# The end of a four-layer decoder: the maximum, its spread and the last sum arranged anew

**Profiler page.** One profiled execution on the slowest core, in us unless ns is written; L12 is line 12 of the kernel. 1 busy time (PEld: TensorE's weight loads), 2 busy tenths in 40 slices (PEclk: granted clock), 3 DMA queues, 4 the chain that ended last, 5 costly groups with the idle time before them and its releaser, 6 DMA issues.

```text
span 390.1 us, 7290 instructions
## 1 busy us (share of the span) xinstructions
PE 323.3 (83%) x2531; PEld 260.5 (67%) x2531; DVE 237.9 (61%) x736; ACT 150.9 (39%) x343; POOL 158.1 (41%) x183
## 2 busy tenths in 40 slices
PE   4969489997786999999999899789799989982633
PEld 3544336876685899999995477669576679961213
DVE  4573756997576155553357999764233234679876
ACT  3514227877312223232411687712054430330361
POOL 3349331333302477767314233340537752434002
PEclk9997959999998899999999999758699999997556
DMA  7990000000121777777240000000021212000001
GB/s 264 428 386 2 0 0 2 1 3 3 44 66 54 243 226 233 232 239 222 96 124 2 0 2 2 2 29 29 27 24 53 54 37 69 0 2 1 0 0 54
DMA packets 17991, 31.69 MB, mean 81 GB/s; under 512 B 2402, under 2 KB 9572, under 8 KB 17316
## 3 DMA queue, kind: packets, MB, share of 16 engines
q1 hardware_dynamic: 15524, 26.24, 19.9%
q0 software_dynamic: 2432, 4.99, 4.9%
HBM read 26.63 MB, written 4.59 MB: 80 GB/s over the span
## 4 chain that ended last, share of the span: by engine, by line
PE 48%; DVE 29%; issue 10%; POOL 5%; DMA 4%; ACT 4%; DVEq 0%; POOLq 0%; ACTq 0%; SPq 0%
PE bank L501 41%; DVE arena L1283 6%; DVE mx L1392 5%; PE bank L524 3%; POOL result_rows L449 2%; DVE stats L1289 2%; POOL arena L434 2%; DMA arena<-token_rows,row_from 2%; DVE y L1306 2%; PE bank L695 1%; DVE hmx L1759 1%; DVE x L1413 1%; PE bank L824 1%; ACT arena L1116 1%; DMA pack_a_sb<-pack_a 1%
## 5 line engine op out<-in xcount | busy, mean ns | idle before, releaser
L501 PE MATMUL bank<-pack_a_sb 128*128 128x128 f32 x420 | 57.0, 294 | 7.5 <-DMA pack_a_sb<-pack_a 4.2
L501 PEld LDWEIGHTS bank<-pack_a_sb 128*128 128x128 f32 x420 | 54.1, 208 | 8.2 <-DMA pack_a_sb<-pack_a 4.2
L1283 DVE TENSOR_TENSOR arena<-arena,bank 128x512 f32<-128x512 f32 (+1 forms) x38 | 23.6, 620 | 55.8 <-PE bank L501 54.9
L434 POOL DMA_INDIRECT arena<-token_rows,row_from x38 | 37.1, 977 | 40.5 <-DVE row_from L1527 29.5
L413 POOL TENSOR_TENSOR arena<-arena 128x512 f16<-128x512 f32 (+1 forms) x32 | 28.6, 916 | 60.3 <-ACT arena L1131 60.3
L449 POOL DMA_INDIRECT result_rows<-arena,row_to x38 | 37.6, 990 | 33.8 <-DVE arena L1555 28.4
L501 PE MATMUL bank<-kblk,arena 128*128 128x385 f32 (+3 forms) x112 | 40.0, 494 | 1.4 <-ACT arena L1100 0.9
L1182 ACT ACTIVATE arena<-bank 128x512 f32<-128x512 f32 (+1 forms) x38 | 20.7, 545 | 47.9 <-PE bank L501 47.9
L501 PE MATMUL bank<-d_sb,arena 128*128 (+1 forms) x274 | 37.2, 276 | 1.8 <-DVE arena L1555 1.8
L1033 ACT ACTIVATE yT<-bank 128x512 f32<-128x512 f32 x16 | 9.6, 598 | 67.8 <-PE bank L524 67.8
L501 PEld LDWEIGHTS bank<-d_sb,arena 128*128 128x128 f32 (+1 forms) x274 | 33.6, 192 | 2.7 <-issue 2.7
(11 more groups left out here) (267 smaller groups left out, 602.0 us busy)
## 6 DMA issues: line engine op xcount, KB each, us to landing
g_ring<-gate SPq DMA_DIRECT2D x23, 256.0 KB
u_ring<-up SPq DMA_DIRECT2D x23, 256.0 KB
d_sb<-down SPq DMA_DIRECT2D x1, 2048.0 KB, 14.5
d_sb<-down SPq DMA_DIRECT2D x1, 1536.0 KB, 23.0
token_rows<-y SPq DMA_DIRECT2D x6, 256.0 KB, 2.2
g_sb<-gate SPq DMA_DIRECT2D x1, 1408.0 KB, 17.1
u_sb<-up SPq DMA_DIRECT2D x1, 1408.0 KB, 19.8
pack_d_sb<-pack_d SPq DMA_DIRECT2D x1, 1175.0 KB, 9.2
```

The source lines that it names most:

```text
L434: pool.indirect_dma_start(xsl[:, s % XR, :], None, token_rows[k], row_of(row_from, s))\
L501: return pe.matmul(o, lhsT=l, rhs=r, start=start, stop=stop, skip_group_check=True)
L1283: return dve.tensor_tensor(o, a, b, op)
```

**Starting point.**

| what | us |
|---|---|
| median of three runs | 391.8 |
| the profiled execution's own time | 391.95 |
| its span in the profile | 390.1 |
| VectorE: `x` of the last norm, second batch | 357.81 to 358.96 |
| VectorE: `y` and maxima | 360.27 to 363.94 |
| ScalarE: eight hidden blocks, L1242 | 368.13, 5.47 long |
| VectorE: eight maxima of them, L1759 | 369.33, 4.99 long |
| ScalarE: eight roundings, L1248 | 376.95, 5.01 long |
| VectorE: last addition ends | 387.42 |
| TensorE's granted clock, 325 to 355 | 1.00 |
| 355 to 357 | 0.58 |
| 358.96 to 386 | 0.50 |

**Computes.**

```python
s  = max(max(y), 1e-8) / 255            # y = layernorm(x), over all tokens
yq = clip(round(y / s), 0, 255) * s
h  = relu(yq @ w1q.T + round(b1 / (s * sw1)) * (s * sw1))
s2 = max(max(h), 1e-8) / 255            # over all tokens and 512 hidden columns
hq = clip(round(h / s2), 0, 255) * s2
e  = hq @ w2q.T + round(b2 / (s2 * sw2)) * (s2 * sw2)
out = x + tanh(g_ffn[3]) * e
```

**Change tried.** The last norm is applied by ScalarE with a scale and a bias, while VectorE takes the maximum of `x` by tile and normalises the eight maxima. `spread_max` is one product that lays all 128 maxima on every partition, and a reduction. Ratios of bias and weight scale are made in the first mixture, so that reciprocals fall away at the end. The row of scales is spread with broadcast columns instead of two diagonals. VectorE does one of ScalarE's eight roundings. POOL takes the last addition of the first batch. The second product runs over the hidden chunks in the outer loop. The dense bias goes ahead of the attention product, in place of six fillers. Fillers are put between the steps of the last block: 50, 12 and 10 around the first maximum, 24 before the second spread, 5 behind it and 2 behind each chunk.

```diff
         gmr = sb("gmr", [P, 4])
+        ratio = sb("ratio", [P, 6])
         sx = sb("sx", [P, 12])
...
         hmx = sb("hmx", [P, 8])
+        xtop = sb("xtop", [P, NT])
         e3 = region([P, NT, D])
-        rowd = region([P, 2, P])
         rowb = region([P, 2, P])
...
             for b in range(B):
-                sp.wait_ge(sem("x_done"), 7 * B + b + 1)
+                sp.wait_ge(sem(f"final{b}"), 1)
                 sp.dma_start(out[b].rearrange("(t p) d -> p t d", p=P),
...
                     rstds(rsq[:, TPB * b:TPB * b + TPB], mvq[:, TPB * b:TPB * b + TPB, 1], eps6, "q3_rstd")
+                    if k == 1:
+                        norm(7, (b,))
                 if k == 0:
...
                     gated_bias(6, "beta", 3)
-            norm(7)
...
                     .then_inc(sem("biased"), 1)
+            pool.wait_ge(sem("biased"), 1)
+            pool.wait_ge(sem("e3m"), 1)
+            pool.tensor_tensor(xs[8][:, 0:TPB, :], e3[:, 0:TPB, :], xb[:, 0:TPB, :], ALU.add)\
+                .then_inc(sem("final0"), 1)
...
                     ins.then_inc(sem("q3T_ps"), 1)
-                    keep_warm(6, 7)
+                    mm(bank[1 + b][:, :], ones[0:1, :], along(row("db")[0:1, :], TPB), stop=False)
                     pe.wait_ge(sem("q3T"), b + 1)
...
                 def dense(b):
-                    mm(bank[1 + b][:, :], ones[0:1, :], along(row("db")[0:1, :], TPB), stop=False)
                     pe.wait_ge(sem("a3T"), b + 1)
...
                 pe.wait_ge(sem("gm"), n + 1)
-                pe.transpose(bank[7][0:1, 0:P], gm[:, n:n + 1], ident).then_inc(sem("gmT_ps"), 1)
-                pe.wait_ge(sem("gmr"), n + 1)
-                mm(bank[7][:, P:P + 1], ones[0:1, :], gmr[0:1, n:n + 1]).then_inc(sem("gmb_ps"), 1)
+                mm(bank[7][:, 0:P], gm[:, n:n + 1].to_broadcast([P, P]), ident).then_inc(sem("gmb_ps"), 1)
...
             def ffn3():
+                keep_warm(50, 5)
+                norm_T(7, (0,))
+                keep_warm(12, 5)
                 spread_max(0)
+                norm_T(7, (1,))
+                keep_warm(10, 5)
                 pe.wait_ge(sem("fqT"), 1)
...
                         mm(bank[1 + c][:, :], f1qT[:, c, :], yqb[:, b, :]).then_inc(sem("h3_ps"), 1)
+                keep_warm(24, 5)
                 spread_max(1)
-                for n in range(2):
-                    pe.wait_ge(sem("rowd"), n + 1)
-                    mm(bank[0][:, n * P:n * P + P], ones, rowd[:, n, :]).then_inc(sem("rowb_ps"), 1)
-                for b in range(B):
-                    for t in range(TPB):
-                        for c in range(4):
-                            pe.wait_ge(sem("h3b"), 4 * b + c + 1)
+                keep_warm(5, 2)
+                pe.wait_ge(sem("rowc"), 1)
+                for j in range(2):
+                    ins = mm(bank[0][:, j * P:j * P + P], sx[:, 9 + j:10 + j].to_broadcast([P, P]), ident)
+                ins.then_inc(sem("rowb_ps"), 1)
+                for b in range(B):
+                    for n, c in enumerate((3, 0, 1, 2) if b == 0 else range(4)):
+                        pe.wait_ge(sem("h3b"), 4 * b + n + 1)
+                        for t in range(TPB):
                             ins = mm(bank[5 + b][:, t * P:t * P + P], h3b[:, c, b, t * P:t * P + P],
-                                     f2qT[:, c, :], start=c == 0, stop=c == 3)
+                                     f2qT[:, c, :], start=n == 0 and t == 0, stop=n == 3 and t == TPB - 1)
+                        keep_warm(2, 2)
                     ins.then_inc(sem("e3_ps"), 1)
...
             att3()
-            norm_T(7)
             ffn3()
...
                     act.activation(a3T[:, b, :], bank[3 + b][:, :], ACT.Copy).then_inc(sem("a3T"), 1)
+                for b in range(B):
+                    act.wait_ge(sem("nmr"), B + b + 1)
+                    for t in range(TPB):
+                        i = TPB * b + t
+                        act.activation(y[:, i, :], xs[7][:, i, :], ACT.Identity, bias=nmr[:, i:i + 1],
+                                       scale=rstd[:, i:i + 1]).then_inc(sem("y"), 1)
+                    norm_T(7, (b,))
...
                     for c in range(4):
-                        act.activation(h3[:, c, b, :], h3[:, c, b, :], ACT.Copy, bias=ROUND, scale=sx[:, 6:7])\
-                            .then_inc(sem("h3r"), 1)
+                        if b == 0 and c == 2:
+                            act.wait_ge(sem("rowb_ps"), 1)
+                            act.activation(rowb[:, :, :].rearrange("p n d -> p (n d)"), bank[0][:, 0:2 * P], ACT.Copy)\
+                                .then_inc(sem("rowb"), 1)
+                        if b == 1 or c < 3:
+                            act.activation(h3[:, c, b, :], h3[:, c, b, :], ACT.Copy, bias=ROUND, scale=sx[:, 6:7])\
+                                .then_inc(sem("h3r"), 1)
...
             att3()
-            norm_T(7)
             ffn3()
...
                     link(dve.reciprocal(isw[:, :], sw[:, :]))
+                    tt(ratio[:, 0:4], w("fb1"), isw[:, 0:4], ALU.mult)
+                    tt(ratio[:, 4:5], w("fb2"), isw[:, 4:5], ALU.mult)
+                    link(tt(ratio[:, 5:6], sw[:, 4:5], tg[:, 7:8], ALU.mult))
                 elif part == 3:
...
                 a3_of(1)
+                def negated(b):
+                    dve.wait_ge(sem("ln_rstd"), 7 * B + b + 1)
+                    dve.scalar_tensor_tensor(nmr[:, tiles(b)], mv[:, tiles(b), 0], -1.0, rstd[:, tiles(b)],
+                                             ALU.mult, ALU.mult).then_inc(sem("nmr"), 1)
+
                 for b in range(B):
...
                     link(ins)
+                    if b:
+                        negated(0)
                     dve.wait_ge(sem("q3_rstd"), B + b + 1)
...
-                for b in range(B):
-                    norm_y(7, b)
-                    dve.wait_ge(sem("y"), NT * 7 + TPB * (b + 1))
-                    ins = dve.tensor_reduce(hmx[:, b:b + 1], y[:, tiles(b), :], AX.XY, ALU.max)
-                link(ins)
-                tt(gm[:, 0:1], hmx[:, 0:1], hmx[:, 1:2], ALU.max).then_inc(sem("gm"), 1)
-
-            def spread_max(n, col):
-
-                dve.wait_ge(sem("gmT_ps"), n + 1)
-                dve.tensor_reduce(gmr[0:1, n:n + 1], bank[7][0:1, 0:P], AX.X, ALU.max).then_inc(sem("gmr"), 1)
+                link(dve.tensor_reduce(xtop[:, :], xs[7][:, :, :], AX.X, ALU.max))
+                negated(1)
+                link(tt(xtop[:, :], xtop[:, :], mv[:, :, 0], ALU.subtract))
+                link(tt(xtop[:, :], xtop[:, :], rstd[:, :], ALU.mult))
+                dve.tensor_reduce(gm[:, 0:1], xtop[:, :], AX.X, ALU.max).then_inc(sem("gm"), 1)
+
+            def spread_max(n, col, done):
+
                 dve.wait_ge(sem("gmb_ps"), n + 1)
-                link(dve.tensor_scalar(sx[:, col:col + 1], bank[7][:, P:P + 1], 1e-8, 1.0 / 255.0, ALU.max, ALU.mult))
-                link(dve.reciprocal(sx[:, col + 1:col + 2], sx[:, col:col + 1]))
+                link(dve.tensor_reduce(gmr[:, n:n + 1], bank[7][:, 0:P], AX.X, ALU.max))
+                link(dve.tensor_scalar(sx[:, col:col + 1], gmr[:, n:n + 1], 1e-8, 1.0 / 255.0, ALU.max, ALU.mult))
+                dve.reciprocal(sx[:, col + 1:col + 2], sx[:, col:col + 1]).then_inc(sem(done), 1)
+                dve.wait_ge(sem(done), 1)
...
             def ffn3():
-                spread_max(0, 0)
+                spread_max(0, 0, "sy")
...
-                link(dve.tensor_scalar(sc1[:, :], sw[:, 0:4], sx[:, 0:1], None, ALU.mult))
-                link(dve.reciprocal(bint[:, :], sc1[:, :]))
-                link(tt(bint[:, :], bint[:, :], w("fb1"), ALU.mult))
-                link(dve.tensor_scalar(bint[:, :], bint[:, :], ROUND, ROUND, ALU.add, ALU.subtract))
-                tt(bint[:, :], bint[:, :], sc1[:, :], ALU.mult).then_inc(sem("sc1"), 1)
+                dve.tensor_scalar(sc1[:, :], sw[:, 0:4], sx[:, 0:1], None, ALU.mult)
+                link(dve.tensor_scalar(bint[:, :], ratio[:, 0:4], sx[:, 1:2], ROUND, ALU.mult, ALU.add))
+                dve.scalar_tensor_tensor(bint[:, :], bint[:, :], ROUND, sc1[:, :], ALU.subtract, ALU.mult)\
+                    .then_inc(sem("sc1"), 1)
                 quantised(1)
...
                 dve.tensor_reduce(gm[:, 1:2], hmx[:, :], AX.X, ALU.max).then_inc(sem("gm"), 1)
-                spread_max(1, 5)
-
-                link(dve.tensor_scalar(sx[:, 7:8], sw[:, 4:5], sx[:, 5:6], None, ALU.mult))
-                link(dve.reciprocal(sx[:, 8:9], sx[:, 7:8]))
-                dve.tensor_copy(sx[:, 11:12], sx[:, 6:7]).then_inc(sem("sh3"), 1)
-                link(tt(sx[:, 8:9], sx[:, 8:9], w("fb2"), ALU.mult))
-                link(dve.tensor_scalar(sx[:, 8:9], sx[:, 8:9], ROUND, ROUND, ALU.add, ALU.subtract))
-                for n in range(2):
-                    dve.tensor_scalar(rowd[:, n, :], ident, sx[:, 7 + n:8 + n], None, ALU.mult)\
-                        .then_inc(sem("rowd"), 1)
```

(36 more changed lines are left out.)

**Effect.** New time over old: 1.013, so slower.

The changed kernel takes 398.74 us (median) against 392.66 for the kernel before: a ratio of 1.013, with a 95% interval of 1.0082 to 1.0179. It is slower, by 3.2 to 7.0 us at the bounds of the interval.

The account below looks back on a forecast made before the run. The last block's chain across the engines, whose waits set the time, was taken as the bound: 2.85 lost - 1.7 won + 0.9 for stores, 2 us slower at most, taken as 0.9; 392.7 us, range 388.5 to 396.0.

Parts of the forecast that it names:

- Fillers delay the spreads of the two maxima: Last block, TensorE's in-order queue: fillers ahead of both spreads; first rounding 2.2 us later, second scale 2.85 us later.
- The chain from the second scale to the last addition: End of the last block: 10.5 us long before, estimated at 8.8 after the change, so 1.7 us won.
- The roundings on VectorE stayed slow beside POOL: Last block: VectorE's roundings stay slow while POOL adds the bias; seven took 4.57 us, three beside POOL 1.4 each.
- The net of the chain: Last block to program end: 2.85 - 1.7 + 0.9, 2 us slower at most; 0.9 taken because the tail may win more.
- What the chain gives if no filler holds it up: Last block: if the fillers ended in time, the chain would give 387 us.
- Both stores now start together, which gives back perhaps 0.9: Program end, behind the last additions: both stores start together, giving back perhaps 0.9 us of the 1.7 won.
- A falling clock as the way to a clear loss: Last block, TensorE: clock falls during hidden products, 24 fillers take 5.4 us more, 398 us; slower by over 1% 0.15.

**Why the prediction was wrong.**

The main cause: two parts of the change cost more than the rest of it wins. In the traces, counted from the last attention, whose work the change leaves nearly alone, to the end of the program, the kernel before takes 53.6 us. The rest of the change brings that to 49.4; fillers queued on TensorE ahead of the spreads bring it to 54.8, and the last addition on POOL, for whose drain the end of the program waits, to 57.6. Without the fillers the changed kernel takes 392.31 us instead of 398.74, with the sum back on VectorE 394.74, and without both 390.08, where the kernel before has 392.7.

- **Fillers delay the spreads of the two maxima: right, and nearly to the tenth.** A spread lays a maximum on every partition; a scale, and the rounding with it, follow from that. Fifty fillers at 0.224 us were to end at 363.7, the first rounding to start at 368.0, the second scale to come at 379.75. With the 3.25 us taken off by which the changed kernel's trace is late before the block begins, it has 363.75, 367.84 and 379.6. The run without fillers splits their cost: 3.7 us up to the first rounding (31.35 against 27.62 us from the last attention), 1.6 between there and the second scale, 0.15 behind it.

- **The chain from the second scale to the last addition: right.** It was 10.5 us long and was put at 8.8; it took 8.95 (382.85 to 391.80). The roundings on VectorE stayed slow beside POOL, but fewer of them than the prediction read: not three but two in the kernel before, 1.49 and 1.48 us, while POOL added the bias, and again two after the change, 1.12 and 1.49, of the last five, which took 3.54 together. No term of its sum hangs on that count. The Trainium skill, in "SBUF — State Buffer", section "SBUF: two separate sides", says that the port pair which VectorE and GpSimd share is an exclusive lock: a GpSimd operation, or one of VectorE in a two-port mode or with two SBUF inputs, whichever starts first, has it for the whole instruction while the other waits. The traces agree: each of these four roundings ended 0.28 us behind the end of one of POOL's additions, and a rounding takes 0.41 once POOL is idle. Which mode the roundings run in, no run here shows.

- **The net of the chain: right as summed, then made smaller without reason.** 2.85 us lost up to the second scale less 1.7 won behind it is 1.15, and the last addition came 1.13 us later, counted from the last attention. The prediction added 0.9 for the stores, which makes 2, and then took 0.9 for the whole, on the hope that the tail might win more. What the chain gives if no filler holds it up was nearly right as well: 387 was named, 4.8 less than the 391.8 of the kernel before, and without fillers the last addition came 4.4 us sooner than in that kernel; the program ended only 1.0 sooner, at POOL's drain.

- **"Both stores now start together, which gives back perhaps 0.9": this step failed.** It is the prediction's whole account of the end behind the last addition. The stores cost nothing: SyncE, which issues them and waits for them, saw both landed 2.4 us after VectorE's last addition before (387.42 to 389.8) and after (391.80 to 394.2). What ended the program was POOL's drain, the DRAIN behind the last instruction of POOL's list, 2.9 us later. The prediction let the end follow from the last addition and the stores, and put what else the end waits for at nothing, though the drain already stood in the trace of before: 9.1 us long, ended at 388.6, with 1.2 us to spare against the stores at 389.8. The drain ends 6.3 us behind POOL's last work, and the change moved the end of that work from 382.34 to 390.74, only 3.5 us ahead of the stores' landing. Put into the kernel before alone, that addition makes it 3 us slower (1.0076, interval 1.0047 to 1.0106).

- **A falling clock as the way to a clear loss: wrong.** The granted clock stayed at 1.00 from 355.6 to 390.8 us in the changed kernel, and the time still came near the 398 us that was given for a fall. That the number fits is luck: the loss came with the clock at 2.4 GHz, and the 24 fillers took 5.5 us, where 5.4 was summed for that clock.

- **What stays open.** 1.1 for the chain and 2.9 for the drain make 4.0, inside the interval of 3.2 to 7.0 but less than the 6.1 between the medians. Of the 6.0 by which the forecast of 392.7 missed, 0.9 is the starting point (391.8 then, 392.66 with a fourth execution), 0.2 the chain and 2.9 the drain; some 2 us have no shown cause. In the profiled executions the second half of the input landed 8.0 us after its issue in the changed kernel and 7.5 with its sum back on VectorE, against 4.8 in the kernel before and 5.0 to 6.0 in the other three; that explains some 3 us between the traces, and nothing of the change has run by then. Whether it is chance or belongs to the programs with fillers was not settled. Two things speak for chance: with the sum back on VectorE, fillers kept, the execution with the 7.5 took 396.41 us where the median of ten is 394.74, and the ratio of 1.0024 (at most 1.0061, or 2.4 us) leaves little beyond the chain's 1.1.

**What to carry to other kernels.**

A filler on an in-order queue is work ahead of whatever comes next: count fillers so that they end before the wait behind them does, and ask first whether a faster TensorE shortens anything there. Here VectorE and ScalarE set the pace between the spreads: the full clock saved 0.4 us at each spread, while the fillers lost 5.4 in all. The end of a program is the last of several things, not the last store alone: look at the drains on its last line. Here POOL's last work would have had to end 6.3 us before the stores landed for its drain to cost nothing.

**What the runs showed of the hardware that was not expected.**

POOL's drain at the end of the program ended 6.3 us behind POOL's last addition in all six traces, whether it was waited for (397.0 against 390.74 after the change) or not (388.6 against 382.34 before). What POOL does in that time no run here shows. On the other engines the drain followed the last work closely: on VectorE within 0.1 us (391.1 + 0.73 against a last addition that ended at 391.80), on TensorE at 390.8, with the last product.

The full clock was worth little in a block of short products: a spread took 0.42 us from its start to the reduction behind it at 2.4 GHz (369.96 to 370.38) and 0.83 at the lower clock (363.43 to 364.26), but the eight hidden blocks from first rounding to second maximum took 8.61 us with fillers and 8.58 without, and the tail from second scale to last addition 8.95 and 8.81 us.
